# Sums of squares of the keys: squares as the stationary operand with two columns of ones

### What is the reference?

```python
def _rmsnorm(x, w, eps=1e-6):
    xf = x.astype(jnp.float32)
    var = jnp.mean(xf * xf, axis=-1, keepdims=True)
    return (xf * jax.lax.rsqrt(var + eps)).astype(x.dtype) * w

q = (hidden_states @ Wq + bq).reshape(b, s, 16, 128).transpose(0, 2, 1, 3)
k = (encoder_hidden_states @ Wk + bk).reshape(b, se, 4, 128).transpose(0, 2, 1, 3)
v = (encoder_hidden_states @ Wv + bv).reshape(b, se, 4, 128).transpose(0, 2, 1, 3)
k, v = jnp.repeat(k, 4, axis=1), jnp.repeat(v, 4, axis=1)
q, k = _rmsnorm(q, qn_w), _rmsnorm(k, kn_w)
scores = jnp.einsum('bhsd,bhed->bhse', q, k) / np.sqrt(128) + attention_mask[:, None]
out = jnp.einsum('bhse,bhed->bhsd', softmax(scores), v)
return out.transpose(0, 2, 1, 3).reshape(b, s, 2048) @ Wo
```

### Which lines change?

The squares are no longer streamed past 32 columns of ones in four column tiles. Each block of 125 columns of squares is loaded as the stationary operand, and two columns of ones are streamed past it, so that the sums come out with the context rows on the partitions: 16 matmuls for a third, each with 125 x 2 results. The copy on ACT and the four transposes are gone; the sums take one PSUM bank of the small ones in place of two. DVE reads every second column of the 32 sums. The plan keeps its `NT` entries for DVE and POOL.

```diff
-        square_sum = st.sb("square_sum", [128, THIRD])
...
-            if op in ("MT", "BC", "SM", "RB", "N", "NT"):
+            if op in ("MT", "BC", "SM", "RB", "N"):
                 tb.number((op, at))
...
                     bank, filled = tb.take(pe, ("N", (b, j)))
-                    for g in range(4):
-                        mm = pe.matmul(bank[32 * g:32 * g + 32, 0:THIRD], ones[:, 0:32], squares[g][:, :], start=True, stop=True)
-                    mm.then_inc(filled, 1)
-
-                def turn_sums(b, j):
-                    tb.copied(pe, ("N", (b, j)))
-                    bank, filled = tb.take(pe, ("NT", (b, j)))
                     for c in range(4):
-                        mm = pe.transpose(bank[0:KC, c * 128:(c + 1) * 128], square_sum[:, c * KC:(c + 1) * KC], ident)
+                        for g in range(4):
+                            at = 2 * (4 * c + g)
+                            mm = pe.matmul(bank[0:KC, at:at + 2], squares[g][:, c * KC:(c + 1) * KC], ones[:, 0:2], start=True, stop=True)
                     mm.then_inc(filled, 1)
...
-                    elif op == "NT":
-                        turn_sums(*at)
...
                     elif op == "NT":
                         n = third_number(*at)
-                        bank, copied = tb.get(v, (op, at))
+                        bank, copied = tb.get(v, ("N", at))
                         if n:
                             v.wait_ge(s["rstd_ready"], n)
-                        sums = bank[0:KC, :].rearrange("p (c g r) -> p c g r", c=4, g=4)[:, :, :, 0]
+                        sums = bank[0:KC, 0:32].rearrange("p (c g r) -> p c g r", c=4, g=4)[:, :, :, 0]
                         v.tensor_scalar(var[:, :, :], sums, 1.0 / 128, 1e-6, ALU.mult, ALU.add).then_inc(copied, 1)
-                        tb.copied(v, (op, at))
+                        tb.copied(v, ("N", at))
                         v.sem_inc(s["var_ready"], 1)
...
-                    elif op == "N":
-                        n = third_number(*at)
-                        bank, copied = tb.get(a, (op, at))
-                        if n:
-                            tb.filled(a, ("NT", (at[0], at[1] - 1) if at[1] else (at[0] - 1, 2)))
-                        a.activation(square_sum[:, :], bank[:, 0:THIRD], ACT.Copy).then_inc(copied, 1)
```

### Where does the old version spend its time?

How to read it: one execution, slowest core, us unless ns; L and a number is a source line. 1 busy time by engine, 2 the same in 40 slices (tenths; PEclk the granted TensorE clock), 3 DMA queues, 4 the chain that set the end, 5 groups by cost and what they waited for, 6 DMA issues and landing times. The chain is left out here.

```text
span 4376.5 us, 77633 instructions
## 1 busy us (share of the span) xinstructions
PE 3774.8 (86%) x29582; PEld 3243.8 (74%) x29582; DVE 2745.8 (63%) x5997; ACT 2060.1 (47%) x3422; POOL 1223.8 (28%) x825
## 2 busy tenths in 40 slices
PE   7999638898899999699999958699999999999967
PEld 5777418787778789587778745488888888888866
DVE  6787664444666444466666657477767776777665
ACT  5787513332444344376777744343534444334413
POOL 2333103342000023111111103344444444444432
PEclk9999859998999999899999979899999999999988
DMA  3333106651000043233332314611111111111102
GB/s 121 106 114 107 51 19 168 181 138 46 1 1 1 1 140 114 84 132 112 106 139 98 126 58 94 101 66 38 46 38 66 38 46 38 56 47 46 38 1 76
DMA packets 179699, 328.16 MB, mean 75 GB/s; under 512 B 76606, under 2 KB 153086, under 8 KB 166198
## 3 DMA queue, kind: packets, MB, share of 16 engines
q1 hardware_dynamic: 179334, 323.19, 24.3%
HBM read 258.13 MB, written 65.03 MB: 74 GB/s over the span
## 5 line engine op out<-in xcount | busy, mean ns | idle before, releaser
L703 DVE CUSTOM_DVE_ANT_0 xh_soft<-xh_s,xh_mask 128x500 f32<-128x500 f32 x768 | 486.8, 675 | 143.5 <-PE xh_s L615 138.2
L625 PE MATMUL xh_t<-tables,xh_soft 128*125 128x128 f32 x3072 | 412.7, 286 | 27.6 <-ACT xh_probsT L875 16.5
L625 PEld LDWEIGHTS xh_t<-tables,xh_soft 128*125 128x125 f32 x3072 | 371.1, 192 | 86.0 <-issue 43.3
L868 ACT ACTIVATE xh_soft<-xh_soft,xh_neg_max 128x1500 f32<-128x1500 f32 x256 | 393.6, 1541 | 23.3 <-DVE xh_neg_max L711 23.2
L875 ACT ACTIVATE xh_probsT<-xh_t 125x512 f32<-125x512 f32 x640 | 338.8, 598 | 102.9 <-PE xh_t L625 102.9
L1473 ACT ACTIVATE xg_values<-xg_s 125x512 f32<-125x512 f32 x192 | 114.0, 594 | 557.7 <-PE xg_s L1282 556.4
L902 POOL TENSOR_TENSOR xh_ctx_low<-xh_ctxT,xh_ctx_high 128x1000 fp32r<-128x1000 f32 x90 | 209.8, 2343 | 452.1 <-ACT xh_ctx_high L855 448.5
L1520 POOL TENSOR_TENSOR xg_added<-xg_soft 125x1344 f32<-125x1344 f32 x64 | 196.1, 3064 | 427.2 <-ACT xg_soft L1482 427.2
L1320 PE MATMUL xg_o<-xg_soft,xg_values 125*128 125x224 f32 x1536 | 306.0, 356 | 4.5 <-DVE xg_attended L1441 4.5
L1320 PEld LDWEIGHTS xg_o<-xg_soft,xg_values 125*128 125x128 f32 x1536 | 288.1, 192 | 17.9 <-issue 12.3
L1402 DVE SCALAR_TENSOR_TENSOR xg_soft<-xg_s,xg_rstd,xgw_maskT 125x224 f32<-125x224 f32 x768 | 281.2, 442 | 26.3 <-PE xg_s L1296 23.8
(11 more groups left out here) (534 smaller groups left out, 10368.9 us busy)
## 6 DMA issues: line engine op xcount, KB each, us to landing
xh_ctxT<-ctxT SPq DMA_DIRECT2D x32, 1500.0 KB, 7.9
xh_values<-ctx SPq DMA_DIRECT2D x16, 1500.0 KB
x_ctxT<-ctxT SPq DMA_DIRECT2D x16, 1500.0 KB, 22.2
x_ctx_rows<-ctx SPq DMA_DIRECT2D x16, 1500.0 KB
ctx_parts<-xh_ctx_high SPq DMA_DIRECT2D x16, 1500.0 KB, 10.9
ctx_parts<-xh_ctx_low SPq DMA_DIRECT2D x16, 1500.0 KB, 14.3
xgw_ctx_high<-ctx_parts SPq DMA_DIRECT2D x45, 500.0 KB, 4.0
xgw_ctx_low<-ctx_parts SPq DMA_DIRECT2D x45, 500.0 KB, 4.8
```

What stands on the lines that cost most here:

```text
L625: mm = pe.transpose(bank[0:KC, i * 128:(i + 1) * 128], soft[m % 8][:, n * KC:(n + 1) * KC], ident)
L703: v.tensor_tensor_reduce(soft[m % 8][:, j * THIRD:(j + 1) * THIRD], bank[:, 0:THIRD], add, 1.0, -3.0e38, ALU.add, ALU.max, tops[g % 2][:, ...
L868: a.activation(soft[m % 8][:, :], soft[m % 8][:, :], ACT.Exp, bias=neg_max[:, m % RING:m % RING + 1], accum_out=sums[:, m % RING:m % RING ...
```

### How fast was the old version?

| what | us |
|---|---|
| median of 3 runs | 4380.11 |
| lowest and highest | 4362.06 and 4381.55 |
| the profiled execution | 4378.35 |
| its span in the trace | 4376.5 |
| PE busy in the span | 3774.8 (86%) |
| PE weight loads | 3243.8 (74%) |
| DVE busy | 2745.8 (63%) |
| ACT busy | 2060.1 (47%) |
| POOL busy | 1223.8 (28%) |

### What was expected?

PE was taken to bound grouped attention: 4.6 to 6.4 us added per batch element, less 0.9 us returned, net 3.7 to 5.5 us for 15 elements, 55 to 82 us. Taking plus 62 us gave 4442 us, range 4403 to 4482 us.

### Did it help?

The edit cost 4.9% of the run time.

The changed kernel takes 4587.44 us (median of 4 runs, 4580.68 to 4592.49); the kernel before takes 4372.40 us in the runs timed beside it (4362.06 to 4381.55). The ratio is 1.0492, with a 95% interval of 1.0459 to 1.0525: slower by 215 us, where 62 us were forecast.

A forecast was written before the change was run, and what follows sets the result against it.

The forecast's parts named there:

- the time of the 16 matmuls: Sums in grouped attention: 32 records take 2.6 to 3.2 us, adding 1.5 to 2.1 us to PE each third.
- The three thirds of the first element: Grouped attention's first batch element: its sums stand in a chain of waits with the copy, so about break even.
- three terms: PE time coming back in grouped attention from removed transposes and ACT's copy, 0.9 us per batch element together.
- The first transposes: First third's transposes, ahead of L1310, which already waits 0.61 us for DVE's diagonal: that wait grows, nothing saved.
- The second: Second third's transposes, hidden by the last column tiles' 0.44 us wait for ACT's squares: only ACT's copy, 0.59 us.
- The third: Third third's transposes on PE in grouped attention: removing them gives back 0.35 us.
- The way to the other side: Sums on PE: loads hidden, 32 records pass in the column tiles' 1.05 us; 4366 us; faster by over 0.5%: 5%.

### Why was the prediction wrong?

The prediction said 62 us slower, within 23 to 102; it was 215 us. The direction and the place were right: PE bounds this stage, and the change gives PE more to do. The main cause of the miss is that of two large costs on PE one was not in the sum at all, the clock (99 us), and the other was too small, the time of the 16 matmuls (117 us where 69 to 96 were reckoned).

**The clock was not in the sum.** Everything was reckoned at the full clock that the stage had had. But behind the new sums, in which PE loads weights and streams two columns behind each load, the granted clock falls to 0.5 (1.2 GHz), though PE is busy without a pause in them, and the matmuls behind then run at half speed: the weighing of the values, 4.81 us before, took 7.45 us after. In the stage the time at the half clock rose from 51 to 249 us; half of the 198 us is 99 us, more than the whole forecast. The runs, by what each changed (us; a drop is a fall of the clock to 0.5, and it is put down to the sums if they were on PE as it came or just before; "behind a wait" means that PE had been idle for over 0.3 us at a stretch in the 5 us before):

| kernel | stage | at the half clock | at the sums, PE not idle before | at the sums, behind a wait | elsewhere |
|---|---|---|---|---|---|
| before | 1449.1 | 51 | 0 | 3 | 48 |
| changed | 1654.6 | 249 | 75 | 109 | 65 |
| changed, 32 columns of ones | 1640.8 | 219 | 44 | 109 | 65 |
| changed, 96 columns of ones | 1596.8 | 123 | 0 | 31 | 92 |
| changed, five tiles for the squares | 1627.0 | 242 | 137 | 20 | 85 |
| changed, 64 columns loaded for 125 | 1548.1 | 171 | 41 | 58 | 72 |
| changed, 96 columns and five tiles | 1541.4 | 58 | 0 | 0 | 58 |
| before, column tiles four times over | 1565.0 | 41 | 0 | 0 | 41 |

It was shown from both sides. With 96 columns of ones streamed in place of two, the loads and waits being the same, the half clock fell to 123 us, the stage by 58 us and the whole time by 69 us. With the kernel before made to run its column tiles four times over, PE was held 3.49 us a third and the half clock was 41 us. Waits of PE bring the clock down too. Nearly all the drops of the kernel before came behind one, and in the changed kernel with 96 columns 48 us of the half clock came in drops behind the new wait of 2.04 us that is told below. But they are neither needed (75 us of drops at the sums with PE not idle before, and 137 with five tiles for the squares) nor enough for the loss. The Trainium skill (page "TensorE: Matmul & The Clock Gate", section "What's actually happening") says that the clock is set by how busy PE has recently been. The trace agrees that it has the two levels 1.0 and 0.5, and the drops behind waits fit, but here a PE that was busy 3.40 of 3.40 us in the sums, and 7.50 of 7.50 us before them, lost its full clock; the runs show that what is streamed matters, and the busy share of the profile does not tell it.

**A record's time was read from the wrong rows.** The 16 matmuls were put at 0.08 to 0.10 us a record, 2.6 to 3.2 us a third, from a group of four two-column records whose matmuls began 0.32 us before the next instruction's. The first of those loads had been pulled ahead under the instruction before. The row of the loads, in the same trace, gives the pace:

```profile
2961.49 0.48 PEld L1329 LDWEIGHTS xg_t<-xg_ones,xg_added 125*112 125x112 f32 x4
2961.89 0.19 PEld L1282 LDWEIGHTS xg_s<-xgw_wv_high,xgw_ctx_high 128*125 128x125 f32 x1
```

From 2961.49 to 2961.89 us four loads of 112 columns took 0.40 us, 0.10 each, and 125 columns take more. Measured: 0.107 us a record and 3.41 us a third. The column tiles, in turn, held PE 0.97 us from their start to the next matmul's, and not the 1.05 us of their row. The added occupancy was 48 x (3.41 - 0.97) = 117 us, 2.44 us a third, where the prediction had 1.5 to 2.1 us a third and counted 45 of the 48 thirds, 69 to 96 us. The three thirds of the first element, which were to break even, did not: from the stage's first matmul to its first scores 38.6 us became 49.2. With 64 columns loaded a record took 0.061 us. The Trainium skill ("TensorE: Matmul & The Clock Gate", section "LDWEIGHTS (loading the stationary operand)") gives the time of a load as its columns over 1.2, in ns: an estimate of 104 ns for 125 columns and 53 ns for 64. The measured 107 ns agrees with it, and the 61 ns is 15% above it.

**What would come back.** The prediction had three terms, 0.9 us an element together.
- The first transposes were to give nothing, because the spreading of the maxima waits for DVE's diagonal anyway. Right in that it gave nothing, but the wait did not grow by the transposes' 0.44 us: it went from 0.61 to 2.04 us, and over the stage from 10.2 to 31.4 us. It ended with DVE's variances, no longer with the diagonal. The three small PSUM banks go round, and with the transposes' bank gone from the rotation, the spreading takes the bank in which the sums lie; so it must wait until DVE has read them, behind a key tile whose squares come late. The timeline of DVE after shows the diagonal ready at 3015.76 and the variances at 3016.98, with PE starting at 3017.12:

```profile
3015.37 0.39 DVE L1416 TENSOR_TENSOR xg_diag<-tables,xg_neg_max 112x224 f32<-112x224 f32 x1
3016.16 0.74 DVE L1371 SCALAR_TENSOR_TENSOR xg_keys_low<-xg_s,column_vectors,xg_keys_high 128x500 fp32r<-128x500 f32 x1 [0.40 <-ACT xg_squares L1452]
3016.81 0.17 DVE L1379 TENSOR_SCALAR xg_var<-xg_t 125x16 f32<-125x16 f32 x1
```

  No run changed the rotation, so the bank is argued from the code and these rows; in every run with the new rotation this wait was about 2.0 us, and in the kernel before with four times the column tiles, 0.60 us.
- The second was to give ACT's copy, 0.59 us. It gave nothing: the wait for the squares ahead of the last sums went from 0.44 to 1.65 us, and over the stage from 11.1 to 25.9 us. ACT may write the next third's squares only when the sums have read the last third's, 3.41 us after they begin, and PE's own work between the second and third sums is shorter. A fifth tile for the squares took this wait away, and the stage became 28 us shorter, some 4 of them by the clock. What did come back there was PE's wait for the copy itself, 0.92 us ahead of the second transposes, which the prediction left out: 16 us in all.
- The third, 0.35 us, is gone from PE's queue as said.

**The sum as measured.** Occupancy +117 us; clock +99; the wait ahead of the spreading +21; the wait for squares +15; transposes 48 x 0.42 = -20; the wait for the copy -16. That makes 216 us, against 205.5 between the two stages. The waits are not where the 10 us too many lie: PE's idle time in the stage grew by 20 us, as their three terms say, and only 4.5 of the 249 us at the half clock fell on an idle PE. What makes the busy side smaller than its terms stays open.

**The way to the other side**, that PE hides the loads so well that the 32 records pass in the time of the column tiles, did not happen: at the full clock the sums of a third took 3.41 us again and again, the 32 loads one behind the other.

### What carries over to other kernels?

A matmul with few columns costs its load, and a float32 one two loads: count loads by columns (0.107 us for 125 here), and read their pace from the start of one load to the start of the next, not from the matmuls. In this stage 3.4 us of loads with next to nothing streamed brought the clock down, and 3.5 us of 500-column matmuls did not, so a change that puts some microseconds of load-only work among dense matmuls has to be priced at both clock levels. And when an operation leaves a rotation of buffers, ask who now inherits whose buffer, and which engine must have read it by then.

### What did the runs show of the hardware?

- Streaming more can be faster: 96 columns of ones in place of two, their results thrown away, made the changed kernel 69 us faster (4587.44 to 4518.69 us; the stage 58 us), as each load of 125 float32 columns (0.107 us) hides that many columns: the sums of a third held PE 3.41 us either way.
- The granted clock fell to 0.5 while PE had no idle time at all (7.50 of 7.50 us busy ahead of a third's sums and 3.40 of 3.40 in them), and how much it fell depended on the columns streamed: 249, 219 and 123 us of half clock in the stage with 2, 32 and 96 columns.
- A wait counts there as well: with 96 columns the clock fell at the sums only where PE had waited 1.65 us for the squares (31 us of half clock), and with that wait removed it fell at no sums.
- The stage became shorter by nearly half of the half-clock time that went: 14 us for 31, 58 us for 126.
